# Narrow attention rebuilt: scores on 32-row tiles, mixing that comes out turned, the experts' weight split on GpSimd

**Profile.** The page is one execution under the profiler, slowest core; times in us unless marked ns, Lnnn a source line. Parts: engine busy times, 40 slices in busy tenths (PEclk is TensorE's granted clock), DMA queues, the critical chain, the costliest instruction groups (busy, mean ns, idle before and its releaser), DMA issues. The chain is left out here.

```text
span 936.8 us, 20819 instructions
## 1 busy us (share of the span) xinstructions
PE 802.9 (86%) x6004; PEld 667.6 (71%) x6004; DVE 665.7 (71%) x1597; ACT 515.8 (55%) x1156; POOL 530.4 (57%) x763
## 2 busy tenths in 40 slices
PE   1689899874768999469999999999999999859997
PEld 1557677654747788347888888888888888747886
DVE  4478888845754689347878788777887887526884
ACT  2457767634546854235655655655655555416664
POOL 6478898833036779255556556556555554205663
PEclk9879999975559999779999999999999999979999
DMA  3711110008602333220111101111111110001221
GB/s 107 190 39 53 48 39 33 25 18 290 255 29 77 98 104 97 67 65 21 38 44 43 42 28 36 36 36 42 36 42 42 36 34 19 7 18 62 73 71 52
DMA packets 59294, 58.46 MB, mean 62 GB/s; under 512 B 14458, under 2 KB 55806, under 8 KB 58466
## 3 DMA queue, kind: packets, MB, share of 16 engines
q1 hardware_dynamic: 55826, 48.42, 16.3%
q0 software_dynamic: 3408, 9.31, 3.7%
HBM read 42.11 MB, written 15.60 MB: 62 GB/s over the span
## 5 line engine op out<-in xcount | busy, mean ns | idle before, releaser
L1946 POOL TENSOR_TENSOR w_rnorm<-w_ssq,minus_half 128x4 f32<-128x4 f32 x128 | 129.2, 1020 | 16.3 <-DVE w_ssq L1847 14.7
L1939 POOL TENSOR_TENSOR w_pn<-w_probs,w_rsums 128x256 f32<-128x256 f32 x64 | 39.2, 613 | 170.2 <-DVE w_rsums L1855 170.2
L1766 PE MATMUL w_o_ps<-w_weights,e_weights 128*128 128x256 f32 x768 | 109.0, 292 | 1.4 <-DVE e_weights L1871 1.4
L1717 PE MATMUL w_q_ps<-w_weights,w_xnt 128*128 128x512 f32 x384 | 103.1, 404 | 0.1
L1847 DVE TENSOR_REDUCE w_ssq<-w_squares 128x4 f32<-128x516 f32 x128 | 87.6, 689 | 18.4 <-ACT w_squares L1794 14.3
L1766 PEld LDWEIGHTS w_o_ps<-w_weights,e_weights 128*128 128x128 f32 x768 | 97.5, 194 | 1.7 <-DVE e_weights L1871 1.7
L1815 ACT CAST e_weights<-w_y_ps 128x512 fp32r<-128x512 f32 x64 | 37.7, 589 | 89.9 <-PE w_y_ps L1755 89.7
L1717 PEld LDWEIGHTS w_q_ps<-w_weights,w_xnt 128*128 128x128 f32 x384 | 72.1, 191 | 21.0 <-DVE w_qn L1863 4.1
L1871 DVE TENSOR_TENSOR e_weights<-w_y_ps,e_weights 128x512 fp32r<-128x512 f32 x64 | 44.2, 690 | 38.2 <-ACT e_weights L1815 37.6
L666 POOL TENSOR_TENSOR n_kb<-n_kt,n_mask 128x512 f32<-128x512 f32 x64 | 64.8, 1043 | 4.9 <-ACT n_kt L512 4.9
L1710 PE MATMUL w_k_ps<-w_weights,w_cts 128*128 128x512 f32 x192 | 62.3, 433 | 4.8 <-DVE w_kn L1863 3.7
(11 more groups left out here) (265 smaller groups left out, 2131.8 us busy)
## 6 DMA issues: line engine op xcount, KB each, us to landing
rows_scratch<-e_yb SPq DMA_DIRECT2D x39, 128.0 KB, 1.8
n_xt<-in_x_dram SPq DMA_DIRECT2D x16, 128.0 KB, 2.3
n_xres<-in_x_dram SPq DMA_DIRECT2D x16, 128.0 KB, 2.1
x_scratch<-n_xres SPq DMA_DIRECT2D x16, 128.0 KB, 1.7
w_weights_raw<-in_w_wo_dram SPq DMA_DIRECT2D x1, 2048.0 KB, 14.1
w_weights_raw<-in_w_wq_dram SPq DMA_DIRECT2D x1, 2048.0 KB, 13.6
normed_scratch<-ternary SPq DMA_DIRECT2D x4, 512.0 KB, 13.0
w_xt<-x_scratch SPq DMA_DIRECT2D x16, 128.0 KB, 2.1
```

Source lines behind the costliest of these rows:

```text
L1717: mm = pe.matmul(q_ps[:], xnt[:, a, k, :], wq[:, b, k, cols], start=(a + b + k == 0), stop=(b == 1 and k == DK - 1))
L1766: mm = pe.matmul(o_ps[:, 0:DIM], y[:, a, h, :], w.product(b, q * QUAD + h), start=(q + h + a + b == 0), stop=(q == NQ - 1 and h == QUAD - ...
L1946: pool.tensor_tensor(rnorm[:, i, :], ssq[:, i, :], minus_half[:].to_broadcast([P, QUAD]), ALU.pow).then_inc(rnorm_made, 1)
```

**Old kernel.**

- time, median of 3 runs: 937.55 us (931.9 to 938.18)
- profiled execution: 938.55 us, its span 936.8 us
- busy in the span: PE 802.9, DVE 665.7, ACT 515.8, POOL 530.4 us
- busy in 60 to 100 us (40.0 us, granted clock 1.00): PE 36.59, DVE 31.99, ACT 28.95, POOL 34.20 us
- busy in 100 to 150 us (50.0 us, granted clock 1.00): PE 45.04, DVE 42.32, ACT 35.59, POOL 44.26 us
- ScalarE per tile: two copies of turned probabilities, 581 ns each; exponentials 1062 ns; logarithm and exponential of the norm's root 111.77 to 112.32 us
- TensorE, starts in one iteration: turning of queries and keys 110.68, mixing 111.12, turning of x 112.85, scores 113.17 us
- VectorE per tile: squares' sum 711 ns; probabilities' sums 944 and 407 ns
- GpSimd per tile: four key blocks, 1042 ns each

**Reference program.**

```python
q = _ln((x @ Wq + bq).reshape(b, s1, H, HD), qn_w, qn_b)          # H = 16, HD = 16
k = _ln(kv[..., :HD], kn_w, kn_b);  v = kv[..., HD:]              # 48 keys; k_dca, v_dca: 16 keys
ctx = _attn(qT, k, v) + _attn(qT, k_dca, v_dca)                   # softmax(q k^T * SCALE) @ v, each kind alone
return ctx @ Wo + bo                                              # then added to x
```

**Change tried.**

- Scores: GpSimd's key blocks are gone. ScalarE writes the turned keys twice, scaled for even and for odd heads (`key_norms` is zero on the other heads' rows), and 16 matmuls on tiles of 32 rows (two heads) with 128 columns each take the place of 4 matmuls with 512. Each row group writes its own PSUM bank; maxima and shift go over all 16 heads at once, in two instructions each where there were four.
- Mixing: the values are stationary (32 columns), the turned probabilities move (64 columns); the result comes out turned, so that the copy of `cx` and its turning fall away.
- One PSUM bank, `turn_ps`, serves the turned queries and keys and both halves of the turned probabilities; before there were two.
- The split of the experts' weights goes to GpSimd, and the lists of ScalarE and VectorE have a new order.

```diff
         qkn = sb("qkn", [P, 2 * HEADS, HD])
         qt = sb("qt", [P, 2, NC, P])
-        kt = sb("kt", [P, NC, P])
-        kb = sb("kb", [P, 2, NC, 2, HC, SEQ])
+        kb = sb("kb", [P, 2, NC, 2, P])
...
+        vx_ps = bank("vx_ps", [P, 512])
         t_ps = bank("t_ps", [P, 512])
-        qkt_ps = bank("qkt_ps", [P, 2, NC, P])
-        s_ps = [bank(f"s_ps{c}", [P, HC, SEQ]) for c in range(NC)]
-        pt_ps = bank("pt_ps", [P, PAIRS // NC, P])
-        cx_ps = bank("cx_ps", [P, PAIRS, 2, 2 * HD])
+        turn_ps = bank("turn_ps", [P, 2 * NC, P])
+        s_ps = bank("s_ps", [P, ROWS, 512])
+        s_view = s_ps[:, :, 0:2 * NC * SEQ].rearrange("p r (g k) -> p r g k", k=SEQ)
...
                     pe.wait_ge(qt_made, u.n + 1)
                     pe.wait_ge(kb_made, (u.n + 1) * 4)
+                    wait(pe, shift_made, u.n * 2)
                     for c in range(NC):
-                        wait(pe, shift_made, (u.n - 1) * 4 + 2 * c + 2)
                         for b in range(2):
                             half = slice(b * SEQ, (b + 1) * SEQ)
-                            mm = pe.matmul(s_ps[c][half].rearrange("p h k -> p (h k)"), qt[:, u.m % 2, c, half],
-                                           kb[:, u.m % 2, c, b].rearrange("p h k -> p (h k)"), start=True, stop=True)
-                        mm.then_inc(s_made, 1)
+                            for r in range(ROWS):
+                                rows = slice(32 * r, 32 * (r + 1))
+                                mm = pe.matmul(s_ps[half, r, c * P:(c + 1) * P].rearrange("p (s k) -> p s k", s=2),
+                                               qt[rows, u.m % 2, c, half], kb[rows, u.m % 2, c, :, half],
+                                               start=True, stop=True)
+                    mm.then_inc(s_made, 1)
 
                 def project(u):
...
 
                 def turn_qk(u):
                     pe.wait_ge(qkn_made, u.n + 1)
-                    wait(pe, kt_out, u.n * 2)
                     wait(pe, qt_made, u.n)
+                    wait(pe, kb_made, u.n * 4)
+                    wait(pe, pt_out, (u.n - 2) * NC)
                     for i in range(2 * NC):
-                        mm = pe.transpose(qkt_ps[:, i // NC, i % NC, :],
+                        mm = pe.transpose(turn_ps[:, i, :],
...
-                        for i in range(PAIRS // NC):
-                            hp = c * (PAIRS // NC) + i
-                            mm = pe.transpose(pt_ps[:, i, :], pn[:, 2 * hp:2 * hp + 2, :].rearrange("p h k -> p (h k)"),
+                        if c == 0:
+                            pe.wait_ge(qt_made, done_by(u.n + 3))
+                            pe.wait_ge(kb_made, done_by(u.n + 3) * 4)
+                        for r in range(ROWS):
+                            first = (r * NC + c) * 2
+                            mm = pe.transpose(turn_ps[:, r, :], pn[:, first:first + 2, :].rearrange("p h k -> p (h k)"),
                                               ident[:])
                         mm.then_inc(pt_made, 1)
                     return turn
 
                 def mix(u):
                     pe.wait_ge(vb_made, (u.n + 1) * 4)
-                    wait(pe, cx_out, u.n * 2)
-                    for hp in range(PAIRS):
-                        if hp % (PAIRS // NC) == 0:
-                            pe.wait_ge(pt_out, u.n * NC + hp // (PAIRS // NC) + 1)
-                        mm = pe.matmul(cx_ps[:, hp], pt[:, hp, :], vb[:, u.m, hp].rearrange("p b c d -> p (b c d)"),
-                                       start=True, stop=True)
-                    mm.then_inc(cx_made, 1)
-
-                def turn_cx(u):
-                    pe.wait_ge(cx_out, (u.n + 1) * 2)
                     wait(pe, res_made, u.n)
-                    pe.wait_ge(xnt_lo, done_by(u.n + 6))
-                    for k in range(DK):
-                        mm = pe.transpose(t_ps[:, 256 + k * P:256 + (k + 1) * P], cx[:, k * P:(k + 1) * P], ident[:])
+                    for c in range(NC):
+                        pe.wait_ge(pt_out, u.n * NC + c + 1)
+                        for b in range(2):
+                            half = slice(b * SEQ, (b + 1) * SEQ)
+                            for r in range(ROWS):
+                                mm = pe.matmul(t_ps[32 * r:32 * (r + 1), 256 + c * P + b * SEQ:256 + c * P + (b + 1) * SEQ],
+                                               vb[:, u.m, c * ROWS + r, b].rearrange("p c d -> p (c d)"),
+                                               pt[:, c * ROWS + r, half], start=True, stop=True)
                     mm.then_inc(cxt_made, 1)
 
                 def output(u):
                     pe.wait_ge(cxt_lo, u.n + 1)
                     for a, b in ((0, 0), (1, 0), (0, 1)):
                         for k in range(DK):
-                            mm = pe.matmul(t_ps[:, 256:256 + DIM], cxt[:, a, k, :], wo[:, b, k, :],
+                            mm = pe.matmul(t_ps[:, 0:DIM], cxt[:, a, k, :], wo[:, b, k, :],
                                            start=(a + b + k == 0), stop=(b == 1 and k == DK - 1))
                     mm.then_inc(o_made, 1)
 
                 def turn_x(u):
                     pe.wait_ge(xn_made, u.n + 1)
                     wait(pe, xnt_lo, u.n)
-                    wait(pe, res_made, u.n - 5)
+                    wait(pe, vb_made, u.n * 4)
                     for k in range(DK):
-                        mm = pe.transpose(t_ps[:, k * P:(k + 1) * P], xn[:, k * P:(k + 1) * P], ident[:])
+                        mm = pe.transpose(vx_ps[:, 256 + k * P:256 + (k + 1) * P], xn[:, k * P:(k + 1) * P], ident[:])
                     mm.then_inc(xnt_made, 1)
 
-                pipeline(pe, TILES, PER, [(5, scores), (7, turn_cx), (2, project), (6, turn_probs(0)), (7, output),
+                pipeline(pe, TILES, PER, [(5, scores), (2, project), (6, turn_probs(0)), (7, output),
                                           (6, turn_probs(1)), (3, turn_qk), (6, mix), (1, turn_x)], LEAD)
...
+                    for kind, (first, end) in enumerate(KINDS):
+                        src = turn_ps[:, NC:].rearrange("p c (b k) -> p c b k", k=SEQ)[:, :, :, first:end]
+                        for s in range(2):
+                            dst = kb[:, u.m % 2, :, s].rearrange("p c (b k) -> p c b k", k=SEQ)[:, :, :, first:end]
+                            act.activation(dst, src, ACT.Identity, bias=key_norms[:, s, 1 + 2 * kind:2 + 2 * kind],
+                                           scale=key_norms[:, s, 2 * kind:1 + 2 * kind]).then_inc(kb_made, 1)
 
                 def copy_probs(c):
                     def copy(u):
-                        wait(act, cx_made, u.n)
-                        half = PAIRS // NC
+                        wait(act, cxt_made, u.n)
                         act.wait_ge(pt_made, u.n * NC + c + 1)
-                        act.copy(pt[:, c * half:(c + 1) * half, :], pt_ps[:]).then_inc(pt_out, 1)
+                        act.copy(pt[:, c * ROWS:(c + 1) * ROWS, :], turn_ps[:]).then_inc(pt_out, 1)
                     return copy
-
-                def copy_mixed(u):
-                    act.wait_ge(cx_made, u.n + 1)
-                    wait(act, cxt_made, u.n)
-                    for b in range(2):
-                        half = slice(b * SEQ, (b + 1) * SEQ)
-                        act.copy(cx[half, :].rearrange("p (a d) -> p a d", a=PAIRS), cx_ps[half, :, b, :]).then_inc(cx_out, 1)
...
-                def split_high(u):
-                    act.wait_ge(next_in, 16 * len(following.loads))
-                    following.high(act, u.n * NEXT, NEXT).then_inc(next_hi, 1)
+                    act.copy(xnt[:, 0], vx_ps[:, 256:512].rearrange("p (k n) -> p k n", k=DK)).then_inc(xnt_hi, 1)
 
                 act.preload_act_table_set("natural_log_exp_and_others")
-                pipeline(act, TILES, PER, [(7, cx_high), (2, square), (6, split_high), (6, copy_probs(0)),
-                                           (5, exps), (6, copy_probs(1)), (2, root_seed), (6, copy_mixed),
-                                           (1, x_high), (3, copy_qk), (2, spread_values)], LEAD)
+                pipeline(act, TILES, PER, [(7, cx_high), (2, square), (6, copy_probs(0)), (2, root_seed), (5, exps),
+                                           (6, copy_probs(1)), (2, spread_values), (1, x_high), (3, copy_qk)], LEAD)
                 act.wait_ge(tables_in, 16)
 
             @block.vector
...
-                        for kind, (first, end) in enumerate(KINDS):
-                            dve.tensor_reduce(smax[:, kind, c * HC:(c + 1) * HC], s_ps[c][:, :, first:end], X,
-                                              ALU.max).then_inc(max_made, 1)
+                    dve.wait_ge(s_made, u.n + 1)
+                    for kind, (first, end) in enumerate(KINDS):
+                        dve.tensor_reduce(smax[:, kind, :].rearrange("p (r g) -> p r g", r=ROWS), s_view[:, :, :, first:end], X,
```

(92 more changed lines are left out.)

8 lines of the change are left out of this document (removed).

**Forecast.** It took a ring of waits through ScalarE to bound the narrow attention at 9.7 us, the old period. Savings of 4 us at the ends and about 0.15 us in each of fifteen iterations made 6.5 us: 931 us, range 910 to 951.

**Outcome.** Slower: a run takes 0.72% more time than it did.

The changed kernel takes 945.12 us (median of 19 runs, 939.21 to 950.24) against 938.18 us of the kernel before (19 runs): a ratio of 1.0072, 95% interval 1.0056 to 1.0088. It is slower by 0.7%. The profiled execution took 941.35 us with a span of 939.6 us and is one of the quicker ones, 3.8 us under its median; the profiled execution of before lies 0.4 us over its own. So the two traces show only 2.8 us of the 6.9 us. The clock differs too: over the whole span the profiled execution was granted 0.914 (1.00 is full speed), the median one 0.902.

A forecast was written before the change was run, and what follows sets the result against it.

The forecast's parts named there:

- the relief would mostly not come through: Narrow attention's sixteen iterations: every engine is relieved, but the period stays 9.7 us; 6.5 us in all remain as gain.
- a ring through ScalarE: Narrow attention: turning queries and keys waits for ScalarE's second probabilities copy, behind root and exponentials; the cycle takes 9.7 us.
- scores and mixing take 1.2 to 1.4 us each: Narrow attention on TensorE: 32 short records each, priced at the wide attention's 43 ns, replacing 1.94 and 1.90 us.
- nothing else waits: Narrow attention: the 9.7 us cycle counts a wait for the second probabilities copy, and none ahead of turning x (0.32 us).
- TensorE keeps its clock: Narrow attention: unstated assumption; TensorE's terms are priced from earlier profile rows, with no term for a lower clock.
- 0.15 us less per iteration: Narrow attention: about 0.15 us saved in each of fifteen iterations, from fewer waits ahead of the projection.
- filling and draining give 4 us: Ends of the narrow attention: 4 us saved, as key blocks and the cx detour were pure latency there.
- The way to the slower side: Scores and mixing stay at 1.9 us each: cycle 10.9 us, kernel 952 us; slower by over 1% had chance 0.24.
- GpSimd's new share: Narrow attention: GpSimd, 88% busy, loses 4.2 us of key blocks; no cost is named for the weight split it receives.

**Why the prediction was wrong.**

The main cause: the change takes work away from TensorE but makes the iterations hardly shorter at full clock, and TensorE's granted clock fell from 1.00 to 0.86. At the lower level its matmuls take up to twice as long: the six of the first projection 1.64 us in place of 0.97. Those of the projections, which ScalarE waits for, took 2.67 us per iteration before and take 3.66 us after. One trace shows the cost directly: iterations of the changed kernel at a granted clock of 1.00 took 9.9 to 10.0 us, those at 0.84 or 0.85 took 10.8 to 11.2, those at 0.72 took 12.0 and 12.2; the kernel before took 10.03 us. Ten iterations came to 109.1 us, 8.8 us more than before. The counter-test is a run with seven useless matmuls per iteration put into TensorE's two pauses, and nothing else changed: the clock was back at 1.00, the projections took 2.75 us, and the kernel 933.0 us in place of 945.1. That is 12.1 us, more than the 6.9 us by which the change lost.

Point by point:

- **That the relief would mostly not come through.** Right. The forecast held that a ring through ScalarE, in which the turning of queries and keys waits for the second copy of the probabilities, would give 9.7 us per iteration, the old period. At full clock the changed kernel's iterations took 9.9 to 10.0 us and the old ones 10.03. TensorE waited ahead of that turning for 1.37 us per iteration. Turning that half of the probabilities into unused columns of the scores' banks brought the kernel to 936.3 us, although the clock fell to 0.83, and moving the copy ahead of the exponentials brought 940.7 us, with iterations of 9.1 to 9.4 us at full clock.
- **That scores and mixing take 1.2 to 1.4 us each.** Too much. An fp32 matmul shows as two records. The 32 records of the scores took 0.69 us at full clock (7.6 us in 11 iterations of the kernel with the filler matmuls) and those of the mixing 0.65 us. The price was taken from short matmuls of the wide attention at 43 ns, which take 128 rows by 64 columns of the array; here one record takes 20 to 22 ns. The page "TensorEngine Tiling (Array Packing)", section "Theoretical Speedup", of the Trainium skill gives up to 4 times for tiles of 32; the trace shows 1.94 to 0.69 us, 2.8 times, for the scores.
- **That nothing else waits.** Missed. x is turned into the bank of the values, so its turning waits for ScalarE's four copies of them: 1.27 us per iteration. The ring had no term for these copies (1.11 us). This and the point above (1.26 us too much) nearly cancel, so that the ring's sum, whose terms add up to 9.76 us, was near by luck. Nor did the missing wait cost anything at full clock: with x turned in another bank those iterations took 10.0 to 10.2 us, and TensorE stood 0.7 us longer ahead of the turning of queries and keys.
- **That TensorE keeps its clock.** This is the step that failed. Every term was priced by rows at a granted clock of 1.00, and no term stood for a fall. The forecast of 0.15 us less per iteration lies between the two readings at full clock with the filler matmuls (less than 0.1 us in the steady iterations, 10.03 to 9.98; over all fifteen 0.24 us, 9.66 to 9.42); at the clock granted, it became 0.63 us more, 9.4 us in fifteen iterations.
- **That filling and draining give 4 us.** Near, if the iterations are counted by ScalarE's squares: the drain gave 5.1 us, the filling cost 0.4. Counted by the exponentials, as the prediction did, the ends gave 2.7 us and the iterations took 7.4 us more.
- **The way to the slower side.** It was put down to short records that take no less than the old matmuls, 1.9 us, with 952 us. The side was right, the reason was not: at full clock they took 0.69 and 0.65 us.
- **GpSimd's new share.** The forecast gave it no cost. With the split back on ScalarE and VectorE the kernel took 944.9 us, so it has none here.

The two waits were not worth the same. Moving the second half of the probabilities to another bank shortened the chain and lowered the clock further, to 0.83: iterations took 10.2 to 10.5 us there, against 10.8 or more in the changed kernel at 0.84. Moving x to another bank did not shorten the chain; it gained because the clock fell in one iteration of eleven only. The two kernels ended within 0.1 us of each other (936.24 and 936.28) for opposite reasons. With both moved, 935.7 us, iterations took 9.0 to 9.2 us at full clock and 11.2 to 11.5 at 0.70; as the two kinds alternate, part of the shortness of the first may be made up from the second. On the Trainium skill's page "TensorE: Matmul & The Clock Gate", section "HAM oscillation — how this bites in real kernels", matmul bursts with waits between them fall back to the lower level and then run cold. The traces agree in this pattern, 1.00 before and 0.86 with the two pauses, though the waits of the page's kernel are for data and longer than the 1.3 us here.

What stays open is what brings the clock down. The pauses alone do not tell: the changed kernel had the same two in iterations with a fall and without. One wait of 2.06 us per iteration went with a clock of 0.97, two of 1.3 us, or three of 0.6 to 0.9 us, with 0.86 and 0.83. The busy share does not tell them apart either (77.11 us of 110 with the clock at 0.97, 87.63 of 110 at 0.83). And a rival to the pauses is untested: the matmuls on small tiles may hold the clock less well than the full ones they replaced, and the seven fillers, full ones, would mend that as well as the pauses.

**What to carry to other kernels.**

Work taken off TensorE comes back as pauses if another chain then sets the period; look at the granted clock of the stretch afterwards, iteration by iteration (iterations at full clock show the chain, the others what the clock costs), and price every matmul in the chain at both levels before a saving is counted. When PSUM is full and two streams are put into one bank, list for each of them which engine must have emptied the bank first and where that copy stands in its engine's list: that is a new term of the chain. A few filler matmuls in the pauses are a quick test of how much of a loss is the clock, though not of why it fell.

**What the runs showed of the hardware.**

- More work made the kernel faster: 21.9 us of useless matmuls in 110 us, and 12.1 us less in all.
- The clock fell in some iterations and not in others of the same program with the same pauses: in seven of ten of the changed kernel, in one of eleven with x in another bank.
- Matmuls on tiles of 32 rows by 64 columns, and of 128 rows by 32 columns, followed each other at 22 and 20 ns per record (0.69 us for 32 and 0.65 us for 32), half of the 43 ns of the wide attention's 128 by 64.
- A VectorE instruction on 32 elements per partition took 186 ns on average with GpSimd free of the split, and 614 ns in the changed kernel, with the split on GpSimd, up to 1.30 us. The Trainium skill's page "SBUF — State Buffer", section "Who interferes with whom", has an exclusive lock on a port that the two engines share; the trace agrees, as one of these instructions, 1.16 us long, ended at 116.64 us, just after GpSimd's of 115.11 to 116.58 us.
